# First chunk with fp32 key and value products, whole-array queries, and a later q_sb sum

### What does this kernel compute?

```python
# x: 8 x 1024 x 256, 16 heads of 16, hidden size 768
xn = layernorm(x)                                   # no affine part
q = elu(xn @ Wq.T) + 1;  k = elu(xn @ Wk.T) + 1;  v = xn @ Wv.T      # split into heads
kv_state = einsum('bhnd,bhne->bhde', k, v);  k_state = k.sum(axis=2)
attn = einsum('bhnd,bhde->bhne', q, kv_state) / max(einsum('bhnd,bhd->bhn', q, k_state), 1e-6)
local = conv3_depthwise(xn, conv_w) + conv_b        # over the sequence, per channel
h = silu(xn @ (w_gate/127).T) * (xn @ (w_up/127).T) # int32 weights
out = x + (attn + local) @ Wp.T + bp + h @ (w_down/127).T
```

### Which lines change?

- First chunk: x is loaded in two halves on two queues; VectorE normalises two of its four tiles and GpSimd the other two. TensorE transposes the fp32 xn, ScalarE copies the result to xT and to xh, GpSimd makes xl. Keys and values are computed as fp32 matmuls of xT with the raw weights. The queries stay in fp16 pieces, go to banks 4 and 5, and are finished after the Silu work of the step. GpSimd takes the k_sb and q_sb sums and a scaled half of Wk. The weight maxima form four groups (d alone, conv and p last), and the lower halves of Wk and Wv are made at the end of the first step.
- Warm-up: 18 products instead of 24 and 16.
- Queries: the state is a 128 x 136 tile (128 columns and 8 denominators) and each of the 8 products uses all 128 rows, where before each of 16 products used 64 rows and 68 columns. The attention output of a pair of tiles is normalised by one instruction instead of two.
- Steady step: VectorE sums q_sb behind the first product of Silu and up (`hidden(0)`), not ahead of it.

```diff
--- before.py
+++ after.py
@@ -27,12 +27,12 @@
 W_UP = 2.0 ** 14
 H_DOWN = 2.0 ** -20
 TINY = 2.0 ** -96
-WARM_UP = (24, 16)
+WARM_UP = 18
 
 
 D_SPLIT = 4
 X_SPLIT = 4
-FIRST_X_SPLIT = 3
+FIRST_X_SPLIT = 2
...
-    ROWS = 64
-    R = P // ROWS
-    HPR = ROWS // HD
-    AW = ROWS + HPR
+    AW = P + HPB
...
-        GROUPS = [["k", "v", "q"], ["g", "u"], ["d", "cw", "cb", "p"]]
+        GROUPS = [["k", "v", "q"], ["g", "u"], ["d"], ["cw", "cb", "p"]]
...
-        MAX_BANK, SPREAD = 4, 5
+        MAX_BANK = [7, 7, 7, STATE]
+        SPREAD_COL = 2 * P
+        FIRST_TURNED = [6, 5]
+        FIRST_Q = 4
         WP = [4, 5]
         DOWN = [gate_bank(J - 2), 7]
...
-            sp.dma_start(x_in[:, 0, :, :], x_v[0]).then_inc(x_loaded[0], 16)
+            sp.dma_start(x_in[:, 0, 0:2, :], x_v[0][:, 0:2, :]).then_inc(first_x[0], 16)
             load_weights("q", wqT, w_raw["q"][:, :, :])
             load_weights("g", wgT, ffn_rows("g", wgT))
             load_weights("u", wuT, ffn_rows("u", wuT))
-            sp.dma_start(bp_sb[:, :], bp.rearrange("(o n) -> o n", o=1).broadcast_to([P, D])).then_inc(bias_in, 16)
-            turn_x(0, 0)
+            sp.dma_start(x_in[:, 1, :, :], x_v[1]).then_inc(x_loaded[1], 16)
+            load_weights("d", wdT, ffn_rows("d", wdT))
             load_weights("p", wpT, w_raw["p"][:, :, :])
-            load_weights("d", wdT, ffn_rows("d", wdT))
...
-            normalise(0, 0)
-            normalise(0, 1).then_inc(xn_ready, 1)
-            normalise(0, 2)
+            normalise(0, 2).then_inc(xn_ready, 1)
             normalise(0, 3).then_inc(xn_ready, 1)
-            put_xT(0, 0)
-            add_x(0, 0)
+
+            pool.wait_ge(first_xh, 1)
+            nc.gpsimd.tensor_tensor(xl[:, 0, :, :, :], xT[:, 0, :, 1:1 + CHUNK].rearrange("p k (i t) -> p i k t", i=TILES),
+                                    xh[:, 0, :, :, :], ALU.subtract).then_inc(first_xl, 1)
+            pool.wait_ge(scaled[0], 1)
+            pool.sem_inc(norms_due, 1)
+            nc.gpsimd.tensor_scalar(kv_w[0][:, :, 0:D], w_raw["k"][:, :, :], col(scale_up, "k"), None,
+                                    ALU.mult).then_inc(k_hi, 1)
+            for p in range(2):
+                pool.wait_ge(k_parts, p + 1)
+                nc.gpsimd.tensor_tensor(k_sb[:, 2 * p:2 * p + 2, :], k_exp[:, p, :, :], k_relu[:, p, :, :],
+                                        ALU.add).then_inc(k_ready, 1)
 
...
                     layernorm(nb, ncx)
+                    if isinstance(b, int) and b == 0 and c == 0:
+                        for p in range(2):
+                            pool.wait_ge(xn_h_ready, p + 1)
+                            tiles = slice(2 * p, 2 * p + 2)
+                            nc.gpsimd.tensor_tensor(xn_l[:, tiles, :], xn[:, tiles, :], xn_h[:, tiles, :],
+                                                    ALU.subtract).then_inc(xn_l_ready, 1)
+                        add_x(0, 0)
                     add_x(nb, ncx)
-                if ahead:
                     put_xT(nb, ncx)
+                if isinstance(b, int) and b == 0 and c == 0:
+                    pool.wait_ge(q_parts, 1)
+                    pool.wait_ge(q_read, 1)
+                    nc.gpsimd.tensor_tensor(q_sb[:, 0, :, :], q_exp[:, :, :], q_relu[:, :, :],
+                                            ALU.add).then_inc(q_ready, 1)
             run(pool, step)
...
-            high(q_w[0][:, :, :], w_raw["q"][:, :, :], "q", q_hi)
+            for p in range(2):
+                act.wait_ge(first_turned, p + 1)
+                nc.scalar.activation(xT[:, 0, :, 1 + p * PAIR:1 + (p + 1) * PAIR], halves(FIRST_TURNED[p]),
+                                     ACT.Copy).then_inc(first_xT, 1)
+            act.wait_ge(first_xT, 2)
+            nc.scalar.activation(xh[:, 0, :, :, :], xT[:, 0, :, 1:1 + CHUNK].rearrange("p k (i t) -> p i k t", i=TILES),
+                                 ACT.Copy).then_inc(first_xh, 1)
...
-                                         scale=k_flip).then_inc(k_flipped, 1)
+                                         scale=k_flip if past else -1.0 / X_UP).then_inc(k_flipped, 1)
                     nc.scalar.activation(k_relu[:, p, :, :], ps[:, bank:bank + 2, 0:D], ACT.Relu,
-                                         scale=k_down)
+                                         scale=k_down if past else 1.0 / X_UP)
+                    if not past and p == 0:
+                        high(q_w[0][:, :, :], w_raw["q"][:, :, :], "q", q_hi)
...
                 key_parts(0)
                 key_parts(1)
-                if not past:
+                if past:
+                    query_parts()
+                else:
                     high(u_w[0][:, :, :], ffn_raw["u"][:, :].rearrange("p (k n) -> p k n", k=KT), "u", gate_up_hi)
-                query_parts()
                 nc.scalar.preload_act_table(ACT.Silu)
...
+                        nc.scalar.activation(q_relu[:, :, :], ps[:, FIRST_Q:FIRST_Q + 2, :], ACT.Relu,
+                                             scale=q_down).then_inc(q_read, 1)
                 else:
                     for ac in range(CB):
                         y_high(b, ac, 0)
...
-                weight_maximum(n)
+            weight_maximum("k")
+            dve.wait_ge(rstd_ready, 1)
+            for i in range(2):
+                ins = nc.vector.tensor_scalar(xn[:, i, :], x_in[:, 0, i, :], neg_mean[:, 0, i:i + 1],
+                                              rstd[:, 0, i:i + 1], ALU.add, ALU.mult)
+            ins.then_inc(first_normed, 1)
+            weight_maximum("v")
+            weight_maximum("q")
+            weight_maximum("g")
             across(0)
-            x_low(0, 0, 0)
-            x_low(0, 0, 1)
+            weight_maximum("u")
             powers(0)
             feature_scales("q", q_flip, q_down)
             feature_scales("k", k_flip, k_down).then_inc(scaled[0], 1)
+            across(1)
+            low(q_w[1][:, :, :], w_raw["q"][:, :, :], "q", q_w[0][:, :, :], q_hi, 1, q_lo)
             nc.vector.tensor_scalar(kv_w[0][:, :, D:2 * D], w_raw["v"][:, :, :], col(scale_up, "v"), None,
                                     ALU.mult).then_inc(v_hi, 1)
-            low(kv_w[1][:, :, D:2 * D], w_raw["v"][:, :, :], "v", kv_w[0][:, :, D:2 * D], v_hi, 1, kv_lo)
-            low(kv_w[1][:, :, 0:D], w_raw["k"][:, :, :], "k", kv_w[0][:, :, 0:D], k_hi, 1, kv_lo)
-            weight_maximum("g")
-            weight_maximum("u")
-            low(q_w[1][:, :, :], w_raw["q"][:, :, :], "q", q_w[0][:, :, :], q_hi, 1, q_lo)
-            dve.wait_ge(consts, 7)
-            nc.vector.tensor_reduce(row_mask[:, :], head_mask[:, :].rearrange("p (r n) -> p n r", r=R), AX.X,
-                                    ALU.add).then_inc(mask_made, 1)
-
...
-                        rden[:, p, :, ks, :].unsqueeze(4).broadcast_to([P, R, KT, HPR, HD]),
-                        ALU.mult).then_inc(attn_ready, 1)
+                nc.vector.tensor_tensor(
+                    attn[:, 2 * p:2 * p + 2, :].rearrange("p i (k h e) -> p i k h e", k=KT, h=HPB),
+                    queried(banks, p)[:, :, :, 0:P].rearrange("p i k (h e) -> p i k h e", h=HPB),
+                    rden[:, p, :, :, :].unsqueeze(4).broadcast_to([P, 2, KT, HPB, HD]),
+                    ALU.mult).then_inc(attn_ready, 1)
 
             def put_y(b, c, p, banks):
...
+                        state[:, :, 0:P].rearrange("p k (g n) -> p k g n", n=GROUP),
+                        whole_acc[:, :, 0:GROUP].unsqueeze(2).broadcast_to([P, KT, G, GROUP]),
+                        head_mask[:, :].rearrange("p (g n) -> p g n", n=GROUP).unsqueeze(1)
+                        .broadcast_to([P, KT, G, GROUP]), ALU.mult)
+                    nc.vector.tensor_tensor(state[:, :, P:AW],
+                                            whole_acc[:, :, GROUP:VW].broadcast_to([P, KT, HPB]),
+                                            head_mask[:, 0:P:HD].unsqueeze(1).broadcast_to([P, KT, HPB]),
...
                                                    scalar=f_down, in1=xb[:, c, 2 * p:2 * p + 2, :],
                                                    op0=ALU.mult, op1=ALU.add).then_inc(res_ready, 1)
 
-                if past:
-                    tap(pb, pc, 0, 0)
-                    tap(pb, pc, 1, 0)
-                if past and ahead:
+                if not past:
+                    gate_up_scales()
+                    gate_up_high("g", g_w)
+                    stats(nb, ncx)
+                    weight_maximum("d")
+                    gate_up_low_halves()
+                    hidden(0)
+                    hidden(1)
+                    hidden_low(0)
+                    across(2)
+                    put_state()
+                    hidden(2)
+                    hidden_low(1)
+                    down_scales()
+                    hidden(3)
+                    late_maxima()
+                    hidden_low(2)
+                    hidden(4)
+                    hidden_low(3)
```

(164 more changed lines are left out.)

101 lines of the change are left out of this document (41 added, 60 removed).

### What does the profiler show before the change?

One profiled execution on the slowest core, in us unless ns is written; L12 is line 12 of the kernel. 1 busy time (PEld: TensorE's weight loads), 2 busy tenths in 40 slices (PEclk: granted clock), 3 DMA queues, 4 the chain that ended last, 5 costly groups with the idle time before them and its releaser, 6 DMA issues.

```text
span 515.9 us, 11639 instructions
## 1 busy us (share of the span) xinstructions
PE 497.8 (96%) x4249; PEld 302.7 (59%) x4249; DVE 435.3 (84%) x866; ACT 333.0 (65%) x521; POOL 132.6 (26%) x148
## 2 busy tenths in 40 slices
PE   7978989999999999999999999999999999999997
PEld 7435455664747556574755657465564756647576
DVE  4989798878888988888898888888888889887787
ACT  1576767757576674856667485666748577674770
POOL 3151414050231405023140511414041140401050
PEclk9999999999999999999999999999999999999999
DMA  6935424232523523252342425324242442223012
GB/s 234 269 68 113 86 62 103 42 124 42 164 43 83 124 42 122 41 163 41 78 119 37 132 41 141 62 61 121 38 146 41 114 89 41 86 40 83 3 42 81
DMA packets 70750, 45.90 MB, mean 89 GB/s; under 512 B 35520, under 2 KB 70208, under 8 KB 70720
## 3 DMA queue, kind: packets, MB, share of 16 engines
q1 hardware_dynamic: 61728, 36.58, 24.9%
q0 software_dynamic: 8448, 8.39, 10.8%
q10 hardware_dynamic: 544, 0.52, 0.4%
HBM read 20.32 MB, written 8.39 MB: 56 GB/s over the span
## 4 chain that ended last, share of the span: by engine, by line
PE 73%; DVE 12%; issue 7%; ACT 6%; DMA 1%; POOL 1%; DVEq 0%; ACTq 0%
PE ps L1068 16%; PE ps L984 15%; PE ps L1138 15%; PE ps L1119 11%; PE ps L1128 10%; PE ps L1023 5%; ACT q_neg L490 3%; DVE hid L854 3%; DVE y L765 3%; DVE q_sb L823 2%; DMA x_in<-in_L_attn_x_dram 1%; DVE maxima L617 1%; ACT hh L507 1%; DVE bn_raw L557 1%; ACT act_g L499 1%
## 5 line engine op out<-in xcount | busy, mean ns | idle before, releaser
L499 ACT ACTIVATE act_g<-ps,scales 128x512 f32<-128x512 f32 x96 | 66.0, 687 | 46.5 <-PE ps L1128 45.0
L854 DVE SCALAR_TENSOR_TENSOR hid<-act_g,scales,ps 128x512 f32<-128x512 f32 x96 | 71.3, 744 | 26.8 <-ACT act_g L499 26.7
L860 DVE TENSOR_TENSOR hl<-hid,hh 128x512 f16<-128x512 f32 x96 | 66.5, 693 | 1.5
L352 POOL TENSOR_TENSOR xT<-xh,xl 128x1024 f32<-128x1024 f16 x16 | 33.9, 2121 | 123.8 <-DMA xl<-xn_l 111.1
L1119 PE MATMUL ps<-xh,g_wh 128*128 128x512 f16 x192 | 57.6, 382 | 6.2 <-DVE hid L854 5.8
L507 ACT ACTIVATE hh<-hid 128x512 f16<-128x512 f32 x96 | 59.7, 622 | 5.4 <-DVE hid L854 5.4
L466 ACT ACTIVATE k_neg<-ps,scales 128x512 f32<-128x512 f32 x32 | 22.0, 687 | 57.6 <-PE ps L1068 57.6
L1128 PE MATMUL ps<-xl,g_wh 128*128 128x512 f16 x192 | 57.1, 379 | 0.0
L1128 PE MATMUL ps<-xl,u_wh 128*128 128x512 f16 x192 | 57.1, 379 | 0.0
L1119 PE MATMUL ps<-xh,u_wh 128*128 128x512 f16 x192 | 57.1, 379 | 0.0
L440 ACT ACTIVATE local<-xT,cb,cw 128x512 f32<-128x512 f32 x32 | 24.3, 806 | 42.7 <-POOL xT L352 39.4
(11 more groups left out here) (133 smaller groups left out, 958.5 us busy)
## 6 DMA issues: line engine op xcount, KB each, us to landing
x_in<-in_L_attn_x_dram SPq DMA_DIRECT2D x16, 512.0 KB, 4.1
xb<-bp_sb SPq DMA_DIRECT2D x16, 512.0 KB, 3.4
xb<-in_L_attn_x_dram POOLq DMA_DIRECT2D x16, 512.0 KB, 5.8
out_dram<-out_sb SPq DMA_DIRECT2D x14, 512.0 KB, 2.9
out_dram<-out_sb SPq DMA_DIRECT2D x4, 256.0 KB, 2.1
wg_int<-in_L_ffn_w_gate_dram SPq DMA_DIRECT2D x1, 768.0 KB, 7.3
wu_int<-in_L_ffn_w_up_dram SPq DMA_DIRECT2D x1, 768.0 KB, 8.7
wd_int<-in_L_ffn_w_down_dram SPq DMA_DIRECT2D x1, 768.0 KB, 4.8
```

What stands on the lines that cost most here:

```text
L499: nc.scalar.activation(act_g[:, j % 2, :], ps[:, gate_bank(j), :], ACT.Silu, scale=silu_in).then_inc(silu_ready, 1)
L854: nc.vector.scalar_tensor_tensor(out=hid[:, j % 2, :], in0=act_g[:, j % 2, :], scalar=h_mul, in1=ps[:, gate_bank(j) + 1, :], op0=ALU.mult, ...
L860: nc.vector.tensor_tensor(hl[:, j, :], hid[:, j % 2, :], hh[:, j, :], ALU.subtract).then_inc(hl_ready, 1)
```

### How long did it take before?

| | |
|---|---|
| median of three runs | 517.81 us (517.47 to 517.92) |
| profiled execution, its own time and its span | 517.49 us, 515.9 us |
| granted TensorE clock, mean | 1.000 |
| busy share of PE, DVE, ACT, POOL | 96%, 84%, 65%, 26% |
| PE busy from 0 to 15.80 us (warm-up products mostly) | 12.05 us |
| PE busy from 15.80 to 27.14 us | 9.86 of 11.34 us |
| PE busy from 27.14 to 47.53 us | 16.91 of 20.39 us |
| PE busy from 47.53 to 74.58 us (second chunk) | 25.07 of 27.05 us |
| PE busy from 180 to 240 us (two steady steps) | 59.45 of 60.00 us |

### Did it help?

Run time went down by 1.2%.

The changed kernel took 511.44 us (511.35 to 511.98, four runs), beside 517.68 us for the kernel before in the same comparison: ratio 0.988, 95% interval 0.9865 to 0.9894. It is 6.2 us faster. The forecast was 508.3 us, 504.0 to 513.0.

What follows compares the result with a forecast made beforehand. TensorE was taken to bound the kernel, busy 59.45 of 60 us in the steady state. From 517.8 us, 4.6 for the steady steps and 5.0 for the start came off, queries 0: about 508.3 us, range 504.0 to 513.0.

Steps and rivals of the forecast that it cites:

- The sum of q_sb behind the first `hid`: Steady step: moving VectorE's 1.21 us sum behind `hid` removes TensorE's one pause, 0.35 us in 13 steps, 4.6 us.
- The whole-array queries worth nothing: Query stage: eight products of 136 columns take 1.9 to 2.0 us against 2.00 us for sixteen of 68, counted 0.
- The full-height fp32 products slow, as the early warm-up ones: Rival, query stages: 0.16 us a record loses 0.6 us each step, 9.7 us in 15 stages; 522 us, slower chance 0.04.
- The start worth 5 us: First chunk: keys and values start near 11.6 us, gate and up near 23, the second chunk 5 us earlier.

### Why the range held: two terms missed in opposite directions

The main cause of the 6.2 us is the steady state, not the start: a step of 512 tokens fell from 30.44 to 29.94 us, 6.45 us over 13 steps. Applied to the kernel before with its old first chunk, the two steady parts took it from 517.78 to 510.35 us, more than the whole change gave (511.44 us). TensorE's pause for `hid` was worth 4.2 us of it and its query stage 3.15 us, each measured alone; the new first chunk brought no gain.

**The sum of q_sb behind the first `hid`: right.** Here `hid` is the product of Silu and up, and q_sb holds the finished queries. The forecast was 0.35 us a step and 4.6 us, on the argument that VectorE's 1.21 us sum held `hid` back by 0.4 us and TensorE waited for `hid` once in each step. With this edit alone the kernel took 513.56 us instead of 517.78, 4.2 us less, 0.32 us a step. The 13 waits of TensorE for `hid`, 3.6 us in total, disappeared. That the next `hid`, now behind the sum, costs almost nothing was right as well: the following block's product starts 1.79 us after this one, where an unhindered block takes 1.73 us. One detail was too simple, that the block starts when the one before it ends. It does so in every other step; in the rest it starts 1.90 us after the one before, against 2.16 us in the kernel before.

**The whole-array queries worth nothing: wrong.** The step that failed is the count by columns alone. Sixteen products of 68 columns and eight of 136 have 1088 columns each, and the streams take 1.94 and 1.86 us. But the whole stage, from the end of the products ahead (0.86 us after they start) to the start of those behind, took 2.04 us before and takes 1.86 us now. About 0.1 us of the difference of 0.18 us stood ahead of the 64-row products: they start at 198.93 us, where the group ahead, begun at 197.97, is done at 198.83. Alone this edit took the kernel to 514.63 us from 517.78, 3.15 us less. TensorE's waits for `hid` stayed at 3.6 us with it, so the gain in the steady steps is in TensorE's own stream. TensorEngine Tiling (Array Packing) of the Trainium skill, section Tiling Modes, Key Properties, says that a change of tiling mode drains TensorE. The pause of 0.1 us in front of the 64-row products, absent in front of the 128-row ones, agrees with it; no run here separates the drain from the halved number of products.

**The full-height fp32 products slow, as the early warm-up ones: did not occur.** This was the strongest way to a slower kernel. A record of 136 columns takes 0.116 us (1.86 us for 16), nowhere near 0.16. (The price put on this case, 9.7 us, was also a little more than its own terms give: 0.6 us in 15 stages are 9.0 us.)

**The start worth 5 us: wrong, and by most.** Its first half came nearly as argued. Keys and values started at 10.06 instead of 15.81 us and took 8.9 us, where 7 to 8 were forecast; gate and up started at 23.40 instead of 27.14 us. The failed step is the one from there to the second step. The prediction let TensorE's lead stand until the second chunk, on the argument that VectorE had less to do between the `hid` products. But VectorE had nearly as much work as before, 46.6 us busy in the first 60 us against 48.6, and from 44 to 56 us it was busy 11.8 of 12 us. Its work came out later in three places.

- Early: it waited 2.00 us for the raw Wv, which now arrives at 10.67 us. Wv is issued behind half of x on its queue, and Wd, Wp and the second chunk's x are now loaded in the same microseconds; which of the two delays it more is not separated. The scales of q, k and v were done at 16.7 us instead of 14.1.
- At the end of the first step: two of GpSimd's sums run beside it. A 128x3 operation took 2.06 us beside the sum xT and a 128x6 one 2.15 us beside the first sum of q_sb, where such operations take about 0.2 us. The first of these blocks is old: in the kernel before a 128x1 operation took 2.08 us beside the same sum xT. Only the second is new.
- In the second step: splitting the next x one block earlier put GpSimd's 2.12 us sum xT beside VectorE's last two `hl` (the lower half of `hid`). They took 3.22 us, where they take 1.47 us undisturbed, and the down product waited. With this one split moved back by a block the changed kernel took 509.71 us instead of 511.44.

The rows of the second place, first of the changed kernel, then of the kernel before:

```profile
40.24 2.12 POOL L361 TENSOR_TENSOR xT<-xh,xl 128x1024 f32<-128x1024 f16 x1
40.34 2.06 DVE L656 TENSOR_SCALAR power<-over_all 128x3 int32<-128x3 int32 x1
...
44.17 2.34 POOL L416 TENSOR_TENSOR q_sb<-q_exp,q_relu 128x1024 f32<-128x1024 f32 x1 [1.80 <-ACT q_relu L583]
...
44.38 2.15 DVE L766 TENSOR_SCALAR cw<-cw_raw,scales 128x6 f32<-128x6 f32 x1
```
```profile
44.01 2.12 POOL L352 TENSOR_TENSOR xT<-xh,xl 128x1024 f32<-128x1024 f16 x1
44.06 2.08 DVE L709 SCALAR_TENSOR_TENSOR scales<-power,scales 128x1 f32<-128x1 f32 x1
```

What the lead turned into is a chain of exchanges. With that split moved back, the second step started 2.58 us earlier than in the kernel before, and TensorE then stood 1.69 us waiting for the lower halves of Wk and Wv. Making them earlier turned this into 1.9 us of waiting for `res` (the input plus the down product), and the kernel took 510.52 us. Freeing the scale operation from GpSimd's sum turned it into 2.7 us of waiting for `k_sb` (the finished keys), and the kernel took 510.47 us. In these three kernels and the changed one VectorE ended the second step's second `k_sb` between 55.3 and 56.9 us, and in four with the old first chunk between 55.4 and 56.6 us. The earlier start of TensorE was gone there. On top of both steady parts the new first chunk moved the median from 510.35 to 511.44 us, a cost within the uncertainty of the two comparisons, and to 509.71 us once the split was moved back.

The sum was 9.5 us forecast against 6.2 us measured: 3.2 us too little for the queries, about 6 us too much for the start. Its range of 504.0 to 513.0 us held because these two misses partly cancel, and that is luck: with the start as measured and the queries worth nothing, as forecast, the time would have been 514.6 us.

Not separated: how much of the start's shortfall each of the early Wv wait, the scale operations and the chunk's other VectorE work carries. That VectorE's work as a whole is the limit there is argued from the traces: removing either of the two TensorE waits that were tried gave nothing, but no run took work off VectorE.

### What carries over to other kernels?

In a loop where TensorE is busy 59.45 of 60 us, look for the one wait that repeats. Here a 1.2 us sum that TensorE reads only two steps later stood ahead of a product that it needed at once; moving it gave 4.2 us for three lines. In a start-up, follow the engine that has hardly a pause (here VectorE), not only the one whose products come earlier: a lead of 5.75 us on TensorE was gone before the third step. Before work goes to GpSimd, look at what VectorE runs in the same microseconds.

### What did the runs show of the hardware?

- Even a very small VectorE operation on SBUF tiles could be held up until the GpSimd sum beside it was done. Beside a GpSimd sum of two SBUF tiles (2.35 us) a VectorE operation of 128x6 elements took 2.31 us, and 0.23 us when the sum was moved away; the sum then stretched a pair of taps from 1.41 to 3.51 us. SBUF — State Buffer of the Trainium skill, section Who interferes with whom, describes a port pair shared by the two. By it, a VectorE instruction in one of its two-port modes and a GpSimd instruction exclude each other: whichever issues first holds the pair for the whole instruction, and the other is fully blocked. The 2.31 us beside 2.35 us agree. Which operation was hit, and so whether TensorE waited, depended on the order of VectorE's work.
- Two 64-row products, on the two halves of the array, gained nothing here by being side by side: 32 records of 68 columns took 1.94 us from the first to the next group, 61 ns each, and 16 records of 136 columns take 1.86 us, 116 ns each (a product shows as two records). The same number of columns takes nearly the same time.
- The granted clock can drop in one execution and leave the total alone. In the profiled one it averaged 0.57 from 40 to 44 us, after TensorE had waited 1.00, 0.49 and 1.13 us; the first step's down product took 6.91 us from 39.34 to 46.25, against 5.28 us in a steady step (189.62 to 194.90). Another run of the same kernel had a mean clock of 1.0 and a span of 509.9 us, beside 509.7 us here. With the clock full (the kernel with the later split) the second step starts at 44.79 us and TensorE then waits 1.69 us for VectorE, about what the drop took. A drop is not always hidden so: with GpSimd's sum held back, the clock averaged 0.62 from 56 to 60 us in the profiled execution, the first gate and up block of the second step took 3.07 us instead of 1.74, and the third step started 1.4 us later than in the kernel without that edit.
